# A feed-forward, attention, feed-forward block: one pool of eight PSUM banks and a new order of work on every engine

## The edit

PSUM becomes one tensor of eight banks, and a table gives each tile of each sequence a bank. The waits move out of the helpers and stand between the operations, and the operations of all three layers stand in another order on all engines; high and low parts of a product are ordered apart. Besides:

- half of the layer norms' normalisations go from VectorE to ScalarE, with a shift that GpSimd works out;
- the low half of the second layer's weights goes from GpSimd to VectorE; that of the attention's weights stays on GpSimd;
- most copies of the stacks go to VectorE, and some of the sums too; the full v is one copy instead of two;
- the zeros of v and qk are written by ScalarE at the start, not by GpSimd;
- the first weights come in two transfers, and the outputs are stored in the order 0, 2, 1, 3;
- transposes of the scaled adapter inputs are one per sequence and layer, copied by ScalarE or VectorE.

```diff
-        m.psH = [ps(f"psH{i}", [P, 2, 2 * LEN]) for i in two]
-        m.psY = ps("psY", [P, 2, ST, 2 * P])
-        m.psT = ps("psT", [P, 2 * LEN])
-        bank = ps("psB", [P, 2 * LEN])
...
+        m.ps = ctx.enter_context(nc.psum_tensor("ps", [P, BANKS, BANK], F32))
...
+        att = Attention(nc, ctx, "att", m, {
+            "xT": [5, 3, 6, 3],
...
+            "scores": [
+                [5, 0, 5, 0, 5, 6, 0, 6],
+                [0, 5, 0, 4, 2, 3, 5, 1],
+                [5, 1, 5, 0, 0, 5, 3, 0],
+                [0, 6, 4, 0, 3, 5, 3, 0],
+            ]})
...
+        def norm(s):
+            for t in range(ST):
+                last = e.activation(self.xn_sb[:, s, t, :], self.x_tile(s, t), ACT.Identity, bias=self.nmr[:, s, t:t + 1],
+                                    scale=self.rs[:, s, t:t + 1])
+            last.then_inc(self.xn_act, 1)
...
+        def rstd_and_shift(s):
+            self.power.after(e.tensor_tensor(self.rs[:, s, :], self.ve[:, s, :], self.m.neg_half[:, :], ALU.pow))
+            self.power.wait(e)
+            for t in range(ST):
+                last = e.tensor_scalar(self.nmr[:, s, t:t + 1], self.mv[:, s, t, 0:1], -1.0, self.rs[:, s, t:t + 1],
+                                       ALU.mult, ALU.mult)
+            last.then_inc(self.rstd, 1)
...
+            pool.wait_ge(ff1.variance, 4)
+            f1.rstd_and_shift(3)
...
+            pool.tensor_scalar(aw_sc[:, :], aw_in[:, :], WS, None, ALU.mult).then_inc(aw_scaled, 1)
+            pool.wait_ge(aw_scaled, 1)
...
+            pool.tensor_tensor(m.awl[:, :], aw_sc[:, :], m.awh[:, :], ALU.subtract).then_inc(aw_made, 1)
...
-            f1.xT(2)
-            pe.wait_ge(w2_made, 1)
-            f1.second(0)
-            f1.z1(2)
-            f1.second(1)
...
+            f1.second_hi(0, 0, opens=True)
+            pe.wait_ge(ff1.h_lo, 1)
+            f1.second_lo(0, 0)
+            pe.wait_ge(ff1.h_hi, 3)
+            f1.second_hi(1, 0, opens=True)
+            pe.wait_ge(ff1.xn, 2)
+            f1.xT(2)
+            f1.second_hi(0, 1)
...
+            f1.second_hi(2, 0, opens=True)
+            pe.wait_ge(att.xn, 1)
+            a.xT(0)
+            f1.second_lo(2, 0)
+            f1.hidden_lo(3, 0)
+            pe.wait_ge(ff1.zs, 3)
+            f1.zsT(2, 1)
+            pe.wait_ge(att.xT_hi, 1)
+            a.project_hi(0, 0)
...
+            pe.wait_ge(ff2.h_hi, 8)
+            f2.second_hi(3, 1)
+            pe.wait_ge(ff2.h_lo, 8)
+            f2.second_lo(3, 1)
+            pe.wait_ge(ff2.zs, 4)
+            f2.zsT(2, 2)
+            f2.zsT(2, 1)
+            pe.wait_ge(ff2.zsT_act, 4)
+            f2.adapters2(1)
+            pe.wait_ge(ff2.zsT_act, 5)
+            f2.adapters2(2)
+            pe.wait_ge(ff2.zs, 5)
+            f2.zsT(2, 3)
+            pe.wait_ge(ff2.zsT_dve, 3)
+            f2.adapters2(3)
```

More of the change, by code:

```diff
@@ L31, with __init__, after, wait @@
 ATT_EPS = 1e-12
-GATE_LINKS = 5
 WARM_UPS = 10
+BANKS, BANK = 8, 512
 class Operations:
     pass
-class FeedForward:
-    def __init__(self, nc, ctx, name, mem, x_ready, groups, rounds, xT_banks, hidden_banks, y_banks, places, zsT0,
-                 shared_residuals=()):
+class Counted:
+    def __init__(self, sem):
+        self.sem, self.count = sem, 0
+    def after(self, instruction):
+        instruction.then_inc(self.sem, 1)
+        self.count += 1
+    def wait(self, engine):
+        engine.wait_ge(self.sem, self.count)
@@ L50, in __init__ @@
+class FeedForward(Norm):
+    def __init__(self, nc, ctx, name, mem, rounds, banks):
+        super().__init__(nc, ctx, name, mem)
         sem = lambda what: ctx.enter_context(nc.semaphore(f"{name}_{what}"))
         sb = lambda what, shape, dt: ctx.enter_context(nc.sbuf_tensor(f"{name}_{what}", shape, dt))
[L52 to L55, removed]
         self.rounds = rounds
-        self.round_of = {(layer, s): r for r, pair in enumerate(rounds) for layer, seqs in zip((2, 1), pair) for s in seqs}
@@ L92, in __init__ @@
[L92 to L96, removed]
+        self.place = {item: (r, i) for r, items in enumerate(rounds) for i, item in enumerate(items)}
+        self.banks = banks
+        n_rounds = len(rounds)
+        self.xh, self.xl = sb("xh", [P, BATCH, LEN], F16), sb("xl", [P, BATCH, LEN], F16)
+        self.y_sb = sb("y_sb", [P, BATCH, ST * D], F32)
@@ L124, in zsT_ps_of @@
[L124 to L130, removed]
-    def x_tile(self, s, t):
-        return self.m.x[:, (s * ST + t) * D:(s * ST + t + 1) * D]
-    def vector(self, e):
[L136 to L194, removed]
-            for i in range(n):
[L196 to L202, removed]
-            e.tensor_tensor(zg_rows, ze_rows, sm_rows.unsqueeze(2).broadcast_to([P, nt * n, ER]), ALU.mult)
-            e.tensor_tensor(zs_rows[:, :, 0:3:2, :], ze_rows.unsqueeze(2).broadcast_to([P, nt * n, 2, ER]),
-                            sm_rows.unsqueeze(2).unsqueeze(3).broadcast_to([P, nt * n, 2, ER]), ALU.mult).then_inc(self.gate_chain, 1)
-            e.wait_ge(self.gate_chain, base + 5)
-            e.tensor_tensor(zs_rows[:, :, 1, :], zg_rows, zs_rows[:, :, 0, :], ALU.subtract).then_inc(self.zs, 1)
@@ new lines, in __init__, with xT_bank, hidden_bank, y_bank @@
+        self.y_read = sem("y_read")
+        self.done = sem("done")
+        self.done_pool = sem("done_pool")
+    def xT_bank(self, s):
+        return self.m.ps[:, self.banks["xT"][s], 0:LEN]
+    def hidden_bank(self, s, k):
+        return self.m.ps[:, self.banks["hidden"][s][k], :].rearrange("p (c n) -> p c n", n=LEN)
+    def y_bank(self, s):
+        return self.m.ps[:, self.banks["y"][s], :].rearrange("p (t n) -> p t n", t=ST)
+    def zsT_bank(self, layer, s):
+        return self.m.ps[:, self.banks[f"zsT{layer}"][s], 0:P].bitcast(F16)[0:SK, :]
@@ new lines, in routing, with item_routing @@
+    def routing(self, r):
+        items = self.rounds[r]
+        twos = [s for layer, s in items if layer == 2]
+        if not twos:
+            own = self.m.ps[:, self.banks["gates"][r], 0:len(items) * ST * SB]
+            return own.rearrange("p (i t c) -> p i t c", t=ST, c=SB)
+        if len(twos) == 1:
+            return self.y_bank(twos[0])[:, :, D:D + len(items) * SB].rearrange("p t (i c) -> p i t c", c=SB)
+        return None
+    def item_routing(self, r, i):
+        layer, s = self.rounds[r][i]
+        if self.routing(r) is None:
+            return self.y_bank(s)[:, :, D:D + SB]
+        return self.routing(r)[:, i, :, :]
@@ new lines, in routing_parts, with xT_lo, logits, gates @@
+    def routing_parts(self, r):
+        if self.routing(r) is None:
+            return [(i, i + 1, self.item_routing(r, i).unsqueeze(1)) for i in range(2)]
+        return [(0, len(self.rounds[r]), self.routing(r))]
+    def vector(self, e):
+        m, ops = self.m, Operations()
+        super().vector(e, ops)
+        def xT_lo(s):
+            e.tensor_tensor(self.xl[:, s, :], self.xT_bank(s), self.xh[:, s, :], ALU.subtract).then_inc(self.xT_lo, 1)
+        def logits(r):
+            parts = self.routing_parts(r)
+            for i0, i1, ps in parts:
+                last = e.tensor_reduce(self.mx[:, r, i0:i1, :], ps[:, :, :, ER:ZW], AX.X, ALU.max)
+            self.chain.after(last)
+            self.chain.wait(e)
+            for i0, i1, ps in parts:
+                last = e.tensor_tensor(self.lg[:, r, i0:i1, :, :], ps[:, :, :, ER:ZW],
+                                       self.mx[:, r, i0:i1, :].unsqueeze(3).broadcast_to([P, i1 - i0, ST, E]), ALU.subtract)
+            last.then_inc(self.logits, 1)
+        def gates(r):
+            n = len(self.rounds[r])
+            sm, ze = self.sm[:, r, 0:n, :], self.ze[:, r, 0:n, :, :].rearrange("p i t c -> p (i t) c")
+            zg = self.zg[:, r, 0:n, :, :].rearrange("p i t c -> p (i t) c")
+            zs = self.zs_sb[:, r, 0:n, :, :, 0:ER].rearrange("p i t k c -> p (i t) k c")
+            self.chain.after(e.tensor_reduce(sm, self.ex[:, r, 0:n, :, :], AX.X, ALU.add))
+            summed = self.chain.count
+            for i in range(n):
+                last = e.tensor_tensor(self.ze[:, r, i, :, :].rearrange("p t (e r) -> p t e r", r=R),
+                                       self.item_routing(r, i)[:, :, 0:ER].rearrange("p t (e r) -> p t e r", r=R),
+                                       self.ex[:, r, i, :, :].unsqueeze(3).broadcast_to([P, ST, E, R]), ALU.mult)
+            self.chain.after(last)
+            e.wait_ge(self.chain.sem, summed)
+            self.chain.after(e.reciprocal(sm, sm))
+            self.chain.wait(e)
+            rec = sm.rearrange("p i t -> p (i t)").unsqueeze(2)
+            e.tensor_tensor(zg, ze, rec.broadcast_to([P, n * ST, ER]), ALU.mult)
+            self.chain.after(e.tensor_tensor(zs[:, :, 0:3:2, :], ze.unsqueeze(2).broadcast_to([P, n * ST, 2, ER]),
+                                             rec.unsqueeze(3).broadcast_to([P, n * ST, 2, ER]), ALU.mult))
+            self.chain.wait(e)
```

(280 more changed lines are left out.)

1555 lines of the change are left out of this document (900 added, 655 removed).

## What the kernel has to compute

```python
x = x + 0.5 * ffn(layernorm(x))
x = x + attention(layernorm(x))
x = x + 0.5 * ffn(layernorm(x))

def mole(x, W, b, A, Bm, Rw):                       # E = 3 experts of rank 8
    gates = softmax(x @ Rw)
    zg = einsum('bsd,edr->ebsr', x, A) * gates
    return x @ W + b + einsum('ebsr,erh->bsh', zg, Bm) / 8
ffn = mole2(relu(mole1(x)))                         # 128 -> 512 -> 128

# attention: 16 heads, q and k of 16, v of 8, second-order Taylor features of exp
A = tril(einsum('bhnd,bhmd->bhnm', taylor(q), taylor(k)))
y = einsum('bhnm,bhme->bhne', A, v) / (row sums of A + 1e-12)
return y @ Wo
```

## Where the time went without the edit

| | |
|---|---|
| time, median of 3 runs (lowest to highest) | 104.15 us (103.81 to 104.93) |
| the profiled execution's span, slowest core | 102.5 us (cores 100.5 to 102.5) |
| TensorE busy | 88.8 us (87%) |
| VectorE busy | 76.6 us (75%) |
| ScalarE busy | 60.7 us (59%) |
| GpSimd busy | 45.2 us (44%) |
| granted clock of the profiled core | 0.968 of full speed (others 0.976 to 0.994) |

### One profiled run, no edit

The page is one execution under the profiler, slowest core; times in us unless marked ns, Lnnn a source line. Parts: engine busy times, 40 slices in busy tenths (PEclk is TensorE's granted clock), DMA queues, the critical chain, the costliest instruction groups (busy, mean ns, idle before and its releaser), DMA issues.

```text
span 102.5 us, 2820 instructions; the slowest of 8 cores (100.5 to 102.5 us)
## 1 busy us (share of the span) xinstructions
PE 88.8 (87%) x1107; PEld 64.6 (63%) x1107; DVE 76.6 (75%) x254; ACT 60.7 (59%) x124; POOL 45.2 (44%) x75
## 2 busy tenths in 40 slices
PE   5949936999997857999999998998999999999850
PEld 1316725997985744567467775774656789799720
DVE  4766989678898998986655648589466599987861
ACT  6025425705816949786978688669994355276040
POOL 5524589996022137383472338447954110102000
PEclk9999999599999999999999999999999999999985
DMA  2996000000000000000000000000000000001004
GB/s 57 140 252 235 2 0 0 6 3 3 0 0 6 0 3 0 0 6 0 0 6 0 0 6 0 0 10 0 0 6 0 0 0 6 0 0 51 6 7 147
DMA packets 1821, 2.46 MB, mean 24 GB/s; under 512 B 208, under 2 KB 1328, under 8 KB 1808
## 3 DMA queue, kind: packets, MB, share of 16 engines
q1 hardware_dynamic: 1808, 2.28, 8.7%
HBM read 1.76 MB, written 0.52 MB: 22 GB/s over the span
## 4 chain that ended last, share of the span: by engine, by line
PE 41%; DVE 31%; ACT 8%; issue 6%; DMA 6%; POOL 3%; SPq 2%; DVEq 0%; ACTq 0%
PE psH L593 10%; PE psB L593 8%; DMA x_sb<-x 6%; PE psH L642 6%; DVE ff_hl L213 5%; PE psY L291 4%; PE psH L291 4%; ACT G L523 4%; DVE att_xn L456 3%; PE psT L593 3%; DVE ff_xn_sb L161 2%; PE psY L593 2%; DVE ff_zg L203 2%; POOL ff_rs L275 2%; DVE ff_zs_sb L204 2%
## 5 line engine op out<-in xcount | busy, mean ns | idle before, releaser
L582 POOL TENSOR_SCALAR_AFFINE_SELECT G<-G 128x512 f32<-128x512 f32 x32 | 20.4, 641 | 16.3 <-ACT G L523 15.6
L523 ACT ACTIVATE G<-psH 128x768 f32<-128x768 f32 x16 | 13.1, 818 | 3.2 <-PE psH L593 3.1
L593 PE MATMUL psB<-G,vf 128*32 128x256 f32 (+1 forms) x256 | 13.7, 332 | 0.4 <-POOL G L582 0.4
L523 ACT ACTIVATE G<-psY 128x768 f32<-128x768 f32 x16 | 13.2, 825 | 0.2 <-PE psY L593 0.2
L213 DVE SCALAR_TENSOR_TENSOR ff_hl<-psH,ff_hh 128x512 f16<-128x512 f32 x15 | 10.0, 682 | 1.1 <-ACT ff_hh L255 1.0
L593 PEld LDWEIGHTS psB<-G,vf 128*32 128x32 f32 x256 | 6.7, 109 | 5.7 <-issue 2.1
L275 POOL TENSOR_TENSOR ff_rs<-ff_ve,neg_half 128x2 f32<-128x2 f32 x8 | 6.1, 769 | 9.3 <-DVE ff_ve L155 9.3
L291 PE MATMUL psY<-w2l,ff_hh 128*128 128x155 f16 x56 | 10.0, 247 | 0.0
L291 PE MATMUL psY<-w2h,ff_hh 128*128 128x155 f16 x56 | 10.0, 247 | 0.0
L255 ACT ACTIVATE ff_hh<-psH 128x512 f16<-128x512 f32 x15 | 8.2, 598 | 2.9 <-PE psH L291 2.9
L642 PE MATMUL psH<-ident,qk 128*128 128x128 f16 x128 | 8.9, 219 | 0.3 <-DVE qk L468 0.3
(11 more groups left out here) (175 smaller groups left out, 238.1 us busy)
## 6 DMA issues: line engine op xcount, KB each, us to landing
x_sb<-x SPq DMA_DIRECT2D x4, 128.0 KB, 4.6
out_x<-x_sb SPq DMA_DIRECT2D x4, 128.0 KB, 1.7
aw_in<-attention SPq DMA_DIRECT2D x1, 384.0 KB, 6.3
second_in<-second SPq DMA_DIRECT2D x1, 310.0 KB, 6.4
first_in<-first SPq DMA_DIRECT2D x1, 269.5 KB, 4.5
stack_in<-stack SPq DMA_DIRECT2D x1, 192.0 KB, 5.5
stack_in<-stack SPq DMA_DIRECT2D x1, 48.0 KB, 5.9
```

Of the source, the lines that this page charges most:

```text
L523: e.activation(m.G[:, k, :, 0:SW], m.psS[k % 2][:, :, 0:SW], ACT.Square, bias=1.0, scale=0.25 / (WS * WS)).then_inc(self.squares, 1)
L582: e.affine_select(out=g, in_=g, compare_op=ALU.is_ge, fill=0.0, base=0, pattern=[[0, SP], [1, P]], channel_multiplier=-1).then_inc(self.ma ...
L593: return e.matmul(out, lhsT, rhs, start=start, stop=stop, skip_group_check=True, **kw)
```

## A guess before measuring

TensorE was taken to bound the kernel; 1.2 + 0.3 + 0.9 + 0.8 + 0.2 = 3.4 us off 104.15 gave 100.75, set at 101.2 us for losses to fixed orders, range 97.8 to 104.6.

## Measured

Faster: a run takes 3.5% less time than it did.

The kernel after takes 100.81 us (median of 4, 100.3 to 101.15), beside 104.35 us for the kernel before (median of 4). The ratio is 0.9654, with a 95% interval of 0.9597 to 0.9711: 3.5% faster. The profiled execution spans 98.8 us on its slowest core.

The account below looks back on a forecast made before the run.

Parts of the forecast that it names:

- a gain of over 1% as the likeliest case: Whole kernel: faster by over 1% at chance 0.70, within 1% at 0.15, slower at 0.15.
- TensorE bounds 40 to 90 us, so little can come from there: From 40 to 90 us TensorE is busy 48.4 of 50 us; interleaving can return at most 1.6 us.
- The 0.8 us that free banks were to return in this stage: Attention stage: sequences stop about once for a square (0.81 us); free banks return half of 1.6 us, 0.8 us.
- 1.2 us at 14 to 20 us, since the second layer no longer queues behind a transpose: Second-layer work goes ahead of the transpose of sequences 2 and 3, and that pair is split: 1.2 us.
- 0.3 us for the clock: At 14 to 20 us the granted clock is 0.79; 0.3 us is taken for the clock.
- 0.9 us at 30 to 40 us from weaving attention work into the feed-forward: Sequence 0's attention work enters the first feed-forward, and ScalarE takes part of VectorE's normalisations: 0.9 us.
- The low parts of the attention weights end well ahead of use: Both low parts stay on GpSimd before and after, and end well ahead of use; no term in the sum.
- The tail gives 0.2 us: At the end, second-layer logits, gates, transpose, residual and store follow each other in both orders: 0.2 us.
- The way to the slower side, a stop of 0.5 us at a dozen score pairs: Amid interleaved layers, late gates or squares stop TensorE 0.5 us per score pair: 106.5 us; slower had chance 0.15.
- the 2.4 forecast: Up to 40 us: the terms 1.2 us (14 to 20), 0.3 us (clock) and 0.9 us (30 to 40).
- the 0.45 us that it took off for losses: Whole kernel: 100.75 us raised to 101.2, as fixed orders that wait for one another lose some gain.
- the first theory after the result: Low half off GpSimd in the kernel before: gate operation under 0.4 us, kernel 0.8 to 1.2 us faster, about 103.3.

## Review

### Why the time was predicted well and its place in part wrongly

The kernel became 3.5% faster (104.35 to 100.81 us) mainly for two reasons. About half is that GpSimd's long operations hold up VectorE much less in the first 25 us. With nothing but those moved (the low half of the second layer's weights to VectorE, the zeros of v and qk to ScalarE, the attention weights held until the normalisations are done) the kernel before took 103.02 us, ratio 0.9826 (0.9751 to 0.9902). The other reason is the hand-over from the first feed-forward to the attention. There TensorE idled 2.53 us between 30 and 40 us before and 1.16 after, and with the first four score pairs alone put back behind the feed-forward the kernel after took 101.83 us, 1.1% more, and TensorE idled 2.16 us there. That the stop came back is clear in the trace; the 1.1% itself is within the overlap of the two intervals. The two, 1.7 and 1.1%, come to some 2.8 of the 3.5%, but they were measured on different kernels and need not add up: put back on GpSimd one at a time in the kernel after, the second layer's low half cost 0.4% and the zeros 0.8%, both inside the intervals. The rest was not isolated.

The forecast was 101.2 us, with a range of 97.8 to 104.6, and a gain of over 1% as the likeliest case. Point by point:

- *TensorE bounds 40 to 90 us, so little can come from there.* The bound was right: the slowest core recorded 720 matmuls in those 50 us after and 711 before, and was busy 48.2 and 48.4 us. The 0.8 us that free banks were to return in this stage did not come; the idle time there rose from 1.26 to 1.79 us (medians over the cores). A pool of banks takes away the wait for a bank, but ScalarE, busy 9.52 of 10 us from 50 to 60, now had the normalisations too. That last link is argued, not tested, and the banks were not tried by themselves.
- *1.2 us at 14 to 20 us, since the second layer no longer queues behind a transpose.* This is the step that failed. Its size was near (from 8 to 30 us TensorE idled 3.4 us before and 2.2 after, sums of medians) but its mechanism was not shown to be the cause. With the new order of the first 18 us alone the kernel before took 107.57 us, and 104.75 with GpSimd out of the way as well, no better than before; in both, the transposes of sequences 2 and 3 stayed one group and the normalisations on one engine. A stop that the forecast passed over stands just ahead on the chain: an operation on 96 values per lane took 1.30 us instead of 0.26, booked as "issue", while GpSimd's low-part operation ran. A piece of "issue" of 1.19 us on the chain is a question, and the forecast did not ask it.
- *0.3 us for the clock.* In the kernel before one core of eight, the profiled one, had a stretch at 1.2 GHz between 14 and 90 us; the kernel after had none on any core. So the clock weighed on the slowest core more than on the median. How much it gave was not isolated.
- *0.9 us at 30 to 40 us from weaving attention work into the feed-forward.* The mechanism was right and the size low: 1.37 us less idle, of which the score pairs put back returned 1.0. The 1.30 us that the forecast read as the price of one pair of normalisations was a stop too: a pair at 29.06 us took 0.60, and this one ran beside GpSimd's sum for the residual (35.45 to 36.85 us), 1.38 or 1.39 us on all eight cores.
- *The low parts of the attention weights end well ahead of use.* They do in the kernel after (made at 23.2 us, first used at 26.25), but the step from there to a price of nothing failed too, since what they hold up meanwhile counts. In the kernel before, on seven of eight cores, the gate operation beside their subtraction took 1.57 or 1.58 us instead of 0.26 and TensorE stood 1.58 or 1.59 us; with GpSimd's jobs moved or held, TensorE waited 0.26. In the kernel after a gate operation still took 0.76 at 19.54, beside the scaling of those weights.
- *The tail gives 0.2 us.* It gave none: from 90 us to the end TensorE idled 4.63 us, before 4.27.
- *The way to the slower side, a stop of 0.5 us at a dozen score pairs.* It did not come; the idle time from 40 to 90 rose by half a microsecond in all. (The forecast's own terms give 106.75 us for it, not 106.5.)

That the total came out right is in part luck. Up to 40 us the idle time fell by 2.66 us (medians), near the 2.4 forecast. Behind 40 us 1.0 us was to come and 0.9 was lost instead; against that stood 1.0 us less of TensorE's busy time, which the forecast had as nearly unchanged, and the 0.45 us that it took off for losses.

The most instructive miss is the first theory after the result. Taking the weights' low half off GpSimd alone made the kernel before 2.9% slower (107.47 us): GpSimd reached its 2.7 us memset 1.0 us sooner, and VectorE's normalisations, which had just ended ahead of it, were caught. On the slowest core four of them took 4.55 us instead of 1.95; TensorE stood 2.64 or 2.65 us on all eight cores, and on all eight the clock fell to 1.2 GHz. The same edit with the memset moved and the attention weights held made it 1.7% faster.

The Trainium skill, SBUF — State Buffer, section "Who interferes with whom", states that VectorE and GpSimd contend for one pair of SBUF ports as an exclusive lock. It says that a VectorE operation with two SBUF inputs contends with a GpSimd operation that reads SBUF, one in a two-port mode (`tensor_scalar` can be) with any, and the one that issues second waits the whole time. The traces agree in two pairs: a gate operation with two SBUF inputs took 1.51 us beside GpSimd's subtraction and 0.35 without it, and a float32 normalisation took 2754 ns beside a memset, which only writes, and some 340 elsewhere. They do not bear out the whole time in every pair. Beside GpSimd's scaling of the attention weights, recorded from 19.20 to 21.50 us in the kernel after, the gate operation that started at 19.54 ended at 20.30. The spans recorded on GpSimd are rough, but there the measurement decides: the gate operation lost 0.5 us, and not the rest of the scaling.

### What to carry to other kernels

Read VectorE and GpSimd side by side wherever a small VectorE operation has several times its usual duration; here the chain showed such a stop as "issue" or as the operation's own time, and not as a wait. Do it on more than the profiled core: the one here missed the stop of 1.6 us that the seven others had. Before taking work off GpSimd, look at what moves forward in its queue and at which VectorE operations it will then meet: relieve it of the longest job too, or hold the next one with a wait (here only all of it together was faster than before). The gain at the hand-over between two stages came with TensorE work of both in one order, and the stage where TensorE was already 97% busy gave nothing, with the free choice of banks as well.

### What the runs showed of the hardware

- VectorE operations that read PSUM kept their time beside the GpSimd memset that stopped the normalisations elsewhere: in the kernel before, low parts at 18.20 and 18.81 us took 0.69 and 0.68 us while the memset of v ran from 17.32 to 19.98.
- A stop was followed by a lower granted clock. With the weights' low half alone taken off GpSimd TensorE stopped for 2.65 us, and behind it matmuls of 155 columns started 0.13 us apart at 1.2 GHz, where the kernel after had them 0.07 us apart at 2.4 GHz.
- GpSimd's operations are longer beside VectorE's as well: in the same kernel two reciprocal roots took 863 and 1247 ns, 12.62 to 14.70 us, while VectorE made three low parts of weights and biases from 12.57 to 14.52; elsewhere a root took about 0.70 us. No run took those low parts away.
